# Graph attention and neighbour maximum on one core: edges packed into 140 blocks instead of 144, in ten batches instead of eleven

**Profiler page.** How to read it: one execution, slowest core, us unless ns; L and a number is a source line. 1 busy time by engine, 2 the same in 40 slices (tenths; PEclk the granted TensorE clock), 3 DMA queues, 4 the chain that set the end, 5 groups by cost and what they waited for, 6 DMA issues and landing times.

```text
span 533.2 us, 6687 instructions
## 1 busy us (share of the span) xinstructions
PE 320.9 (60%) x2012; PEld 228.4 (43%) x2012; DVE 317.6 (60%) x1258; ACT 141.9 (27%) x332; POOL 321.9 (60%) x358
## 2 busy tenths in 40 slices
PE   1958486686778878767755663312654562563684
PEld 1823242562334343435534553212553451452573
DVE  7988567895764858574885338203454452363494
ACT  1641313223251724432565132000011010010121
POOL 7954465325756656742667776774675756766640
PEclk9979595698759795867766656755785767756688
DMA  7989999946879999981157312221121221222221
GB/s 270 416 300 418 377 343 366 368 173 224 338 263 386 404 391 357 318 320 41 40 183 261 118 45 75 54 52 32 49 56 45 60 55 49 64 55 58 60 61 37
DMA packets 29874, 101.05 MB, mean 190 GB/s; under 512 B 7052, under 2 KB 14988, under 8 KB 21644
## 3 DMA queue, kind: packets, MB, share of 16 engines
q1 hardware_dynamic: 17163, 76.79, 37.0%
q0 software_dynamic: 9216, 19.48, 14.3%
q10 hardware_dynamic: 3456, 4.33, 2.3%
HBM read 94.11 MB, written 6.98 MB: 190 GB/s over the span
## 4 chain that ended last, share of the span: by engine, by line
PE 29%; DVE 21%; another core or an unknown queue 17%; issue 15%; POOL 7%; DMA 7%; ACT 2%; SPq 2%; DVEq 0%; POOLq 0%; ACTq 0%
PE psf L1061 9%; POOL G L832 7%; DVE G L1808 6%; PE psf L1301 5%; DVE OQ L1814 4%; DMA adjf<-in_adj_dram 4%; PE psf L1218 3%; PE psf L1289 2%; PE psf L1277 2%; DMA G<-wh_table,idx 2%; PE psf L1163 2%; DMA xsf<-in_x_dram 2%; PE psf L1223 1%; DVE X L1427 1%
## 5 line engine op out<-in xcount | busy, mean ns | idle before, releaser
L832 POOL DMA_INDIRECT G<-wh_table,idx x144 | 142.8, 991 | 115.2 <-issue 49.0
L859 POOL DMA_INDIRECT G<-h_table,idx x124 | 117.3, 946 | 63.3 <-issue 34.1
L1061 PE MATMUL psf<-adjf,packw 128*128 128x512 f16 x256 | 86.4, 490 | 25.0 <-ACT psf L866 16.1
L1808 DVE TENSOR_TENSOR_SCAN G<-adjf,G,psf 128x512 f32<-128x512 bf16 (+2 forms) x38 | 45.3, 1191 | 58.2 <-remote 47.3
L1301 PE MATMUL psf<-G,OQ 128*128 128x128 f32 x288 | 56.5, 350 | 35.5 <-issue 30.4
L1289 PE MATMUL psf<-identf,G 128*128 128x128 f32 x144 | 31.6, 355 | 69.9 <-DVE G L1808 54.5
L1043 ACT COPY G<-psf 128x512 f32<-128x512 f32 (+2 forms) x39 | 21.6, 553 | 176.8 <-remote 107.0
L1301 PEld LDWEIGHTS psf<-G,OQ 128*128 128x128 f32 x288 | 50.0, 256 | 40.8 <-issue 35.4
L1218 PE MATMUL psf<-G,OQ 128*128 128x132 f32 x288 | 52.4, 340 | 17.7 <-issue 12.2
L1061 PEld LDWEIGHTS psf<-adjf,packw 128*128 128x128 f16 x256 | 27.3, 116 | 69.2 <-issue 32.8
L1218 PEld LDWEIGHTS psf<-G,OQ 128*128 128x128 f32 x288 | 45.7, 239 | 21.9 <-issue 21.8
(11 more groups left out here) (192 smaller groups left out, 529.8 us busy)
## 6 DMA issues: line engine op xcount, KB each, us to landing
adjf<-in_adj_dram SPq DMA_DIRECT2D x64, 1024.0 KB
adjf<-keep_table SPq DMA_DIRECT2D x4, 960.0 KB
G<-wh_table,idx POOLq DMA_INDIRECT x144
out_dram<-OQ SPq DMA_DIRECT2D x32, 64.0 KB
G<-h_table,idx POOLq DMA_INDIRECT x124
wh_table<-OQ ACTq DMA_DIRECT2D x4, 272.0 KB, 9.3
wh_table<-OQ ACTq DMA_DIRECT2D x6, 136.0 KB, 7.1
xsf<-in_x_dram SPq DMA_DIRECT2D x3, 256.0 KB, 6.4
```

The source lines that it names most:

```text
L832: pool.indirect_dma_start(G[:, plan.at[k] + b, :], None, wh_table, bass.IndirectOffsetOnAxis(ap=idx[:, n:n + 1], axis=0)).then_inc(gathere ...
L859: pool.indirect_dma_start(line_of(g, q), None, h1_table, bass.IndirectOffsetOnAxis(ap=idx[:, n0 + q:n0 + q + 1], axis=0)).then_inc(line_in ...
L1061: nc.tensor.matmul(o, packw[:, k, :], bits, start=(k == 0), stop=False)
L1808: V.tensor_tensor_scan(S[:, g % 3, 0:w * P], flags[:, n0 * P:(n0 + w) * P], ps[:, g % 3, 0:w * P], start, ALU.mult, ALU.max).then_inc(scan ...
```

**Timings so far.**

| what | value |
|---|---|
| time, median of 3 | 528.06 us |
| profiled execution, its time | 534.83 us |
| profiled execution, its span | 533.2 us |
| TensorE busy | 320.9 us (60%) |
| VectorE busy | 317.6 us (60%) |
| GpSimd busy | 321.9 us (60%) |
| ScalarE busy | 141.9 us (27%) |
| mean granted TensorE clock | 0.721 |
| gathers of layer 0 (L832) | 144, 991 ns mean |
| gathers of layer 1 (L839 and L859) | 18 and 124, about 1 us each (996 and 946 ns) |
| packing matmuls (L1061) | 256, 86.4 us |
| bytes moved | 101.05 MB, mean 190 GB/s |

**Computes.**

```python
w = (1.0 + arange(4096)) ** -0.5;  w = w / w.mean()
adj = uniform(4096, 4096) < clip(0.000976562 * w[:, None] * w[None, :], 0, 1)

h  = maximum(layernorm(x), 0)                       # layer 0: graph attention
Wh = (h @ W).reshape(N, H=4, D=32)
e  = leaky_relu(s_src[:, None, :] + s_dst[None, :, :], 0.2)
e  = where(adj[:, :, None] > 0, e, NEG_INF)
attention = softmax(e, axis=1)
x  = x + elu(einsum('ijh,jhd->ihd', attention, Wh))

h  = maximum(layernorm(x), 0)                       # layer 1: maximum over the neighbours
x  = x + where(any neighbour, max over neighbours j of h[j], 0)
```

**Patch.** The rows are dealt to the tiles anew. Rows 512 to 1023 are in tiles 4 to 7 with 5 blocks each; rows 1024 to 4095 are in tiles 8 to 31 with 3 blocks each, every tile holding every 24th row. Tiles 8 and 9, which had 5 blocks, have 3 and half the groups of words. The batches behind the hub's hold 1, 2, 4, 6, 6, 4, 4 and 4 tiles (8, 16, 20, 18, 18, 12, 12 and 12 blocks); before they held 1, 2, 3, 3, 6, 4, 4, 4 and 4 tiles (8, 16, 15, 15, 18, 12, 12, 12 and 12 blocks). `TAKE`, the number of tiles whose words are read in each turn, is set for one turn fewer. By the formula in `third`, the batch of 20 blocks is selected with three matmuls for each block, the other batches behind the second with two, as before.

```diff
-FAR = 10 * P
+FAR = 8 * P
...
-RESIDUES = [(16, 0, 4), (24, 4, 2), (28, 6, 2)]
+RUNS = [(8, 0, 8), (16, 8, 4), (20, 16, 4), (24, 12, 2), (26, 20, 2), (28, 14, 2), (30, 22, 2)]
...
-    piece(4, 10, lambda i, j: table[4 * P:FAR, :].rearrange("(p g) d -> p g d", p=P)[:, i:j, :])
-    far = table[FAR:, :].rearrange("(u r) d -> u r d", r=88)
-    rest = far[:, 64:88, :].rearrange("u (v g) d -> u v g d", v=4)
-    piece(10, 16, lambda i, j: rest[:, :, i:j, :])
-    for first, c, width in RESIDUES:
-        for half in range(2):
-            ranks = far[:, 0:64, :].rearrange("u (v h c) d -> u v h c d", v=4, h=2)[:, :, half, c:c + width, :]
-            piece(first + half * width, first + (half + 1) * width, lambda i, j, ranks=ranks: ranks[:, :, i:j, :])
+    piece(4, 8, lambda i, j: table[4 * P:FAR, :].rearrange("(p g) d -> p g d", p=P)[:, i:j, :])
+    far = table[FAR:, :].rearrange("(p c) d -> p c d", c=24)
+    for first, c, width in RUNS:
+        piece(first, first + width, lambda i, j, c=c: far[:, c + i:c + j, :])
...
-        return (t, 0, 1, 24 if t < 4 else 16, 8 if t < 4 else 4 if t < 10 else 2, 8 if t < 4 else 5 if t < 10 else 3)
+        return (t, 0, 1, 24 if t < 4 else 16, 8 if t < 4 else 4 if t < 8 else 2, 8 if t < 4 else 5 if t < 8 else 3)
...
-    cuts = [1, 2, 4, 7, 10, 16, 20, 24, 28, tiles]
+    cuts = [1, 2, 4, 8, 14, 20, 24, 28, tiles]
...
-        TAKE = [1, 4, 4, 3, 3, 4, 4, 3, 3]
+        TAKE = [1, 4, 4, 3, 4, 4, 4, 4]
```

**After the run.** The edit saved 2.7% of the run time.

| kernel | median | ratio to the kernel before (95%) |
|---|---|---|
| before, beside the changed kernel | 532.41 us (10 runs) | 1 |
| changed | 516.67 us (10 runs) | 0.9728 (0.9678 to 0.9779) |
| changed, once more on another chip | 510.22 us (6 runs), before 527.63 us | 0.9688 (0.9646 to 0.9730) |

On the 528.06 us of the kernel before, the two ratios are gains of 14.4 and 16.5 us.

A forecast was written before the change was run, and what follows sets the result against it. GpSimd's gathers, one to a block at about 1.25 us each, were taken to set the pace in both stages. From 528 us, 8 us for the first stage and 5 us for the second gave 515 us, 8 times in 10 between 507 and 524.

The forecast's parts named there:

- The 8 us for the first stage: First stage: 5 us less for gathers and up to 6.8 us for one turn fewer, with 4 us given back.
- The gathers set the pace in the first stage, 1.25 us each, 5 us for four: First stage, batch 4 to last batch: 80 gathers instead of 84, about 1.25 us each, 5 us less.
- A turn is worth up to 6.8 us of waits, 4 us of which the larger turns give back: First stage: one turn fewer saves up to 6.8 us of waits; bringing in the matrix and larger sums cost 4 us.
- Four gathers and one group fewer in the second stage: 5 us: Second stage: GpSimd's gathers are nearly always the limit, so four fewer, one group of four, save 5 us.
- The last batches and the way to layer 1's table stay as they are: End of the first stage up to layer 1's table: no change in time expected.
- The other side: First stage: five larger turns take 31 us instead of 24, kernel about 532 us; slower by over 0.5% given 0.09.
- the dense path: Small chance that a tile's edges overflow its blocks and this fallback runs, taking many times as long.

**Why the total was right and the account of it was not.**

**The total.** 515 us was predicted from 528, a gain of 13 us; the changed kernel took 0.9728 and 0.9688 of the time before on two chips, gains of 14.4 and 16.5 us. That lies inside 507 to 524. The direction and the size were right, and so was most of the second stage's part (5 us). The 8 us for the first stage were derived for reasons that mostly fail, and something that the sum didn't hold, how evenly the batches are filled, made up for them: that the total came so near is in part luck.

**The main cause.** The gain has two parts. One is the four blocks fewer in the second stage, 5 us or more. Its gathers behind the completed table of layer 1 took 181.9 and 182.6 us in two traces of the kernel before, and 176.7 and 174.6 us in two of the changed one. With four blocks that hold no edges put back alone, they took 180.2 us, and the kernel was 6.5 to 8.7 us slower.

The other part is the first stage's. It runs in turns: each lays out one batch of tiles and gathers its blocks, one gather on GpSimd to a block, while TensorE sums the batch of two turns before. From the first gather of batch 4 to that of the last batch the kernel before took 145.8 us in both traces, the changed one 132.5 and 132.0 us. Neither the blocks nor the turn made that difference: the four blocks put back left this stretch at 131.8 us, and the turn put back, with batches of four tiles each, at 134.5 us, in a kernel as fast as the changed one (0.9681). What did, so far as it was tested, was the composition of the batches. The kernel with the turn put back, but with batches of four, three, six, three and then four tiles, took 0.9840 (by the five shorter of its twelve runs), 8.4 us more than with even ones. How much of the measured gain is due to it is less sure. On the old rows and blocks, evening the batches gave only 2.4 us (0.9955), though the stretch fell to 137.6 us in the trace.

A large batch among small ones lengthens two turns, the one in which it is laid out and gathered and the one, two turns later, in which it is summed. In the kernel before these took 27.9 and 28.4 us (27.7 and 26.6 us in the second trace), and with even batches 21.0 and 22.0 us. The window of the former turn in the first trace of the kernel before, the two gathers in it before which GpSimd waited, and the next batch's first gather, which waited for nothing:

```profile
187.99:215.87 27.88, 21.14 (x141) 12.88 (x142) 18.74 (x81) 10.40 (x27) 18.58 (x20) 0.76 0.99 367
...
198.81 0.94 POOL L832 DMA_INDIRECT G<-wh_table,idx  x1 [2.30 <-PE psf L1115]
...
206.56 0.94 POOL L832 DMA_INDIRECT G<-wh_table,idx  x1 [1.81 <-PE psf L1146]
...
215.87 1.02 POOL L832 DMA_INDIRECT G<-wh_table,idx  x1 [0.50 <-issue]
```

Here 18 gathers nearly fill the turn, with 4.1 us of waits. In the turn that summed the batch there were 12 gathers and waits of 11.5 us, 10.35 us of them in one piece before the sixth gather, where the kernel makes GpSimd wait for the next batch's offsets. In the changed kernel the two six-tile batches follow each other, the turns that sum them took 25.2 and 23.0 us, and there is one turn fewer.

**"The gathers set the pace in the first stage, 1.25 us each, 5 us for four."** This step failed for the stage as a whole. Eight more gathers in the first stage, 10 us of GpSimd's time, cost 2.7 to 4.8 us, and four empty blocks put back, two of them in the stretch, left it at 131.8 us. It holds turn by turn only where a batch has many blocks: four gathers more behind a batch of 20 made its turn 34.8 us long instead of 30.0 and 29.4, the full 5 us, while four more behind a batch of 12, near the end of the stretch, left its turn and the next at 47.0 us together, beside 48.1 and 46.7. GpSimd was busy for 90 of 146 us in the stretch before the change; gathers issued back to back looked like a bound, but in the late turns GpSimd waited for the chain through TensorE, ScalarE and VectorE, once for 10.35 us. The Trainium skill, page "Perfetto Trace Analysis", section "Identifying the Most-Contended Engine", takes the engine with the highest occupancy as the one to optimize first, and judges TensorE by its weight loads or the work that it does and not by how long its matmuls keep it busy. The traces here neither bear that out nor refute it: before the change GpSimd (321.9 us) and VectorE (317.6 us) both stood at 60%, TensorE's weight loads at 43% (228.4 us), and GpSimd's 60% stood for a pace in one stage and in a few turns of the other.

**"A turn is worth up to 6.8 us of waits, 4 us of which the larger turns give back."** A net of 2.8 us was forecast. Measured against even batches no gain of dropping the turn shows in the times: putting it back, with four tiles in each batch, gave 0.9681 beside 0.9688 and 0.9728. The interval of such a difference is about 3 us, and the stretch was 2.0 and 2.5 us longer in the traces, so a small value isn't excluded. Against the more uneven batches with as many turns as before, the changed ones were worth 6 to 8 us (0.9840 to 0.9728 or 0.9688). The waits of 40.8 us were divided evenly over the six turns, though a quarter of them, 10.35 us, sat in one turn, the one that summed the large batch. That row was read, and named as the longest, but it was put down to turns in general. The question it asked was which batch made that turn so long.

**"Four gathers and one group fewer in the second stage: 5 us."** Right in kind and place, at the low end in size. The gathers behind the completed table took 181.9 and 182.6 us with 144 blocks and 176.7, 174.6, 174.0 and 173.8 us in four traces of kernels with 140, 5 to 9 us less. Eight more gathers without more groups made them 8.3 to 10.5 us longer and the kernel 6.2 to 8.3 us slower, so four alone are worth 3 to 5 us. The rest of the gain may be the group's own work on TensorE and VectorE, which GpSimd waits for now and then; that part is a difference of two runs, no larger than their intervals, and was not measured by itself.

**"The last batches and the way to layer 1's table stay as they are."** True on the whole: from the last batch's first gather to the first one behind the table took 46.3 and 44.0 us before and 47.9 and 44.5 us after.

**The other side.** The strongest case against the change was that packing and summing no longer fit beside each other on TensorE, with turns of 31 us each. Such turns did not come; the changed kernel's turns in the stretch took 23 to 30 us. The edges fitted their blocks, and the dense path did not run.

**What stays open.** Why one uneven batch costs 8 us is only settled in part. That the order of TensorE's queue alone is to blame was tried and fell: with the large batch's sums moved behind the next batch's offsets in the kernel before, that turn took 32.2 us and the kernel was 1.2% slower, VectorE waiting 12.6 us for the sums. VectorE's own order, in which the sums come ahead of its work on those offsets, was left as it was, no run shortened the sums, their copies or what VectorE does with them, and no run took out the points inside a batch at which GpSimd waits for the next batch's offsets and selection. Nor is it known why even batches helped the new deal of rows by 8.4 us and the old one by only 2.4 us (0.9955). On the old deal they were 15, 15, 12, 15, 15, 12 and 12 blocks, not quite even, and the uneven ones on the new deal (20, 9, 18, 9 and three of 12) were more uneven than those of the kernel before; over half of that kernel's runs were longer than the ones its ratio uses. The old deal's stretch shrank by 8 us in the trace while the one ahead of it, whose batches the edit leaves alone, grew by 4 us.

**What to carry to other kernels.**

In a pipeline of turns, look at the longest turn and the batch that made it long, not at the mean wait per turn: evening the batches at a constant number of turns gave here 8.4 us (2.4 us on the old rows), and dropping a turn from even batches nothing that shows in the times. An engine that issues back to back need not be the bound; add known work to it (here eight more gathers) and see how much of it comes out in the time, stage by stage. And when a change does two things, build the kernel with each undone: the forecast total was right here, while of its first stage's two terms the gathers' showed only in turns with many blocks and the turn's hardly showed.

**What the runs showed that was not expected.**

- Ten us of added GpSimd work cost 2.7 to 4.8 us in the first stage and 6.2 to 8.3 us in the second, though its share of busy time in the changed kernel is the same in both: 65% of the stretch in the first (86 of 132.5 us) and 65% in the second (114 of 176.7 us).
- Letting a small matmul go ahead of 54 matmuls of summing made the kernel 1.2% slower: the matmul ran 8.5 us earlier in its turn, VectorE's wait grew from 4.40 to 12.64 us, and GpSimd's moved from the sixth gather of the batch (8.86 us) to the tenth (12.79 us).
- The stretch of the first stage repeats well from chip to chip (145.78 and 145.84 us; 132.51 and 132.00 us, and 130.36 us in a kernel with the same first stage), while whole executions of the kernel before ranged from 522.8 to 537.4 us over the chips.
